# A recurrent block with two layer norms: one loop for all later blocks, no filler matmuls in it, products regrouped among the steps

## What was changed

The fillers leave every block from the third on; block 1 keeps them in four slots and block 0 in all. All blocks from 2 to 31 run in one loop. In a block the down products move to slots 2 to 4, the transpose to slot 6, and the six gate and up products, which had slots 10 to 15, go two to a slot into slots 8 to 10; the two products that shared slot 9 get slots 12 and 13, and slots 14 and 15 hold none. The bias of a block is the product of the identity and a widened bias column. The mixing product and the transpose share a bank for each parity. At the start the weights are loaded in three pieces, x in four, and the first 32 columns of block 0 are computed ahead of the rest. In the tail the two norms are interleaved in another order, the last down product has a bank of its own, and three fillers go.

```diff
+X_EARLY = 8
+X_CHUNKS = [(0, BLK), (BLK, 2 * BLK), (2 * BLK, X_EARLY * BLK),
+            (X_EARLY * BLK, SEQ * BATCH)]
 TAIL_WARM = 8
 WARM = 384
 COLS = 32
+HEAD = 32
...
-        z_bias = sb("z_bias", [D, D])
-        bs_wide, bi_wide = sb("bs_wide", [D, BLK]), sb("bi_wide", [D, BLK])
+        z_col = sb("z_col", [D, 1])
+        z_wide = sb("z_wide", [D, BLK])
+        bi_head, bs_head = sb("bi_head", [D, HEAD - BATCH]), sb("bs_head", [D, HEAD - BATCH])
+        tanh_first = sb("tanh_first", [D, BATCH])
...
-        mix_ps, x1T_ps, gate_ps, up_ps, down_ps = (
-            bank(n) for n in ("mix_ps", "x1T_ps", "gate_ps", "up_ps", "down_ps"))
+
+        mix_bank = [bank("mix_even"), bank("mix_odd")]
+        gate_ps, up_ps, down_ps = (bank(n) for n in ("gate_ps", "up_ps", "down_ps"))
         warm_ps = bank("warm_ps")
 
 
 
+        def mix(parity):
+            return mix_bank[parity][:, 0:D]
+
+        def x1T(parity):
+            return mix_bank[parity][:, D:D + BLK]
+
+        def z(k, i, parity):
+
+            at = i * BATCH
+            if isinstance(k, int) and k == 0 and i == 0:
+                return mix_bank[0][:, 0:BATCH]
+            if isinstance(k, int) and k == 0 and at < HEAD:
+                return pre[1][:, at:at + BATCH]
+            return pre[parity][:, at:at + BATCH]
+
         last_gate = [pre[0], pre[1], gate_ps]
-        last_up = [up_ps, x1T_ps, mix_ps]
-
-
-        wc_loaded, wo_loaded, ffn_loaded = sem("wc_loaded"), sem("wo_loaded"), sem("ffn_loaded")
+        last_down = warm_ps
+        last_up = [up_ps, mix_bank[0], mix_bank[1]]
...
-            sp.dma_start(wc[:], w_chain[:, :]).then_inc(wc_loaded, 16)
-            sp.dma_start(wo[:], w_out[:, :]).then_inc(wo_loaded, 16)
-            sp.wait_ge(bo_cleared, 1)
-            sp.dma_start(bo_sb[0:1, :], bo_row[:, :]).then_inc(wo_loaded, 16)
+            sp.dma_start(wc[:, D:3 * D], w_chain[:, D:3 * D]).then_inc(bwi_loaded, 16)
+            sp.dma_start(wc[:, 0:D], w_chain[:, 0:D]).then_inc(aws_loaded, 16)
+            sp.wait_ge(bwi_loaded, 16)
+            sp.wait_ge(aws_loaded, 32)
             a, b = X_CHUNKS[1]
             sp.dma_start(x_sb[:, a:b], x_t[:, a:b]).then_inc(x_loaded[1], 16)
+            sp.dma_start(wo[:], w_out[:, :]).then_inc(wo_loaded, 16)
+            sp.dma_start(bo_sb[:], bo_row[:, :]).then_inc(wo_loaded, 16)
+            a, b = X_CHUNKS[2]
+            sp.dma_start(x_sb[:, a:b], x_t[:, a:b]).then_inc(x_loaded[2], 16)
+            sp.dma_start(wgu_int[:], w_gate_up[:, :]).then_inc(ffn_loaded, 16)
+            sp.dma_start(wd_int[:], w_down[:, :]).then_inc(ffn_loaded, 16)
+            a, b = X_CHUNKS[3]
+            sp.dma_start(x_sb[:, a:b], x_t[:, a:b]).then_inc(x_loaded[3], 16)
...
+            act.wait_ge(warm_ready, 1)
+            nc.scalar.activation(tanh_first[:], warm[:, 0:BATCH], TANH)
...
-                    if ffn and 13 <= i < 13 + HT:
-                        gate_tanh(k - 1, i - 13)
+                    if ffn and 10 <= i < 10 + HT:
+                        gate_tanh(k - 1, i - 10)
...
             def pre_bias(parity):
-                mm(pre[parity][:, 0:BLK], z_bias[:], row0[:], start=False, stop=True)
+                mm(pre[parity][:, 0:BLK], ident[:], z_wide[:], start=False, stop=True)
...
-            def residual(k, first=False):
-
-                if not first:
-                    pe.wait_ge(y_ready, k)
+            def residual(k):
+
+                pe.wait_ge(y_ready, k + 1)
                 mm(down_ps[:, 0:D], x1_T[:], ident[:], start=True, stop=False)
 
-            def down(k, j, tile=0):
+            def down(k, j, tile=0, down_ps=down_ps):
                 pe.wait_ge(hid_ready, k + 1 + tile)
                 last = mm(down_ps[:, 0:D], hid[:, j, :], wd[:, j * D:(j + 1) * D],
                           start=False, stop=(j == HT - 1))
                 if j == HT - 1:
                     last.then_inc(down_ready, 1)
 
-            def period(k, parity, ffn_down=2, nxt=True):
-
-
+            def period(k, parity, down_job=True):
                 for i in range(STEPS):
                     chain_step(k, i, parity)
-                    keep_warm(WARM)
-                    if not ffn_down and 4 <= i < 8:
+                    if not down_job and 1 <= i < 5:
+                        keep_warm(WARM)
                         keep_warm(192)
                     if i == 0:
                         mix_h(1 - parity)
-                    if i == 1 and nxt:
+                    if i == 1 and down_job:
+                        residual(k - 2)
+                    if 2 <= i < 2 + HT and down_job:
+                        down(k - 2, i - 2)
+                    if i == 5:
                         pre_x(k + 1, 1 - parity)
-                    if i == 2 and nxt:
+                    if i == 6:
+                        turn_x1(k - 1, 1 - parity)
+                    if i == 7:
                         pre_prev_x(1 - parity)
-                    if i == 3 and nxt:
+                    if i == 8 and not down_job:
+                        pe.wait_ge(weights_ready, 2)
+                    if i == 8:
+                        gate(k - 1, 0)
+                        gate(k - 1, 1)
+                    if i == 9:
+                        gate(k - 1, 2)
+                        up(0)
+                    if i == 10:
+                        up(1)
+                        up(2)
+                    if i == 11:
                         pre_bias(1 - parity)
-                    if i == 4 and ffn_down:
-                        residual(k - 2, first=(ffn_down == 1))
-                    if 5 <= i < 5 + HT and ffn_down:
-                        down(k - 2, i - 5)
-                    if i == 8:
-                        turn_x1(k - 1, 1 - parity)
-                    if i == 9:
-                        mix_bias()
+                    if i == 12:
+                        mix_bias(parity)
+                    if i == 13:
                         mix_x(parity)
-                    if 10 <= i < 10 + HT:
-                        gate(k - 1, i - 10)
-                    if 13 <= i < 13 + HT:
-                        up(i - 13)
-
 
             pe.wait_ge(warm_ready, 1)
             for _ in range(6):
                 keep_warm(496)
 
 
-
-            pe.wait_ge(wc_loaded, 16)
+            pe.wait_ge(bwi_loaded, 16)
             mm(gate_ps[:, 0:D], Wi, B_T, start=True, stop=True).then_inc(products, 1)
+            pe.wait_ge(aws_loaded, 32)
             mm(up_ps[:, 0:D], Ws, A_T, start=True, stop=True).then_inc(products, 1)
-            pe.wait_ge(wide_ready, 2)
-            mm(pre[0][:, 0:BLK], B_T, bi_wide[:], start=True, stop=False)
-            mm(pre[0][:, BATCH:BLK], A_T, bs_wide[:, 0:BLK - BATCH], start=False, stop=False)
+            mm(down_ps[:, 0:1], A_T, bs_col, start=True, stop=False)
+            mm(down_ps[:, 0:1], B_T, bi_col, start=False, stop=True).then_inc(products, 1)
+
+            pe.wait_ge(head_ready, 2)
+            mm(z(0, 0, 0), B_T, bi_head[:, 0:BATCH], start=True, stop=False)
+            mm(pre[1][:, BATCH:HEAD], B_T, bi_head[:], start=True, stop=False)
+            mm(pre[1][:, BATCH:HEAD], A_T, bs_head[:], start=False, stop=False)
             pe.wait_ge(folded, 1)
             pe.wait_ge(x_loaded[0], 16)
-            mm(pre[0][:, 0:BLK], BWi_T, x_sb[:, 0:BLK], start=False, stop=False)
+            mm(z(0, 0, 0), BWi_T, x_sb[:, 0:BATCH], start=False, stop=True).then_inc(z_ready, 1)
+            mm(pre[1][:, BATCH:HEAD], BWi_T, x_sb[:, BATCH:HEAD], start=False, stop=False)
             pe.wait_ge(folded, 2)
-            mm(pre[0][:, BATCH:BLK], AWs_T, x_sb[:, 0:BLK - BATCH], start=False,
-               stop=True).then_inc(z_ready, 1)
+            mm(pre[1][:, BATCH:HEAD], AWs_T, x_sb[:, 0:HEAD - BATCH], start=False, stop=True)
 
             for i in range(1, STEPS):
                 chain_step(0, i, 0)
-                keep_warm(WARM // 2 if i in (11, 15) else WARM)
-                if i in (6, 7, 10, 12, 13, 14):
+                keep_warm(WARM)
+                if i in (8, 11, 14):
                     keep_warm(192)
                 if i == 1:
+                    mm(pre[0][:, HEAD:BLK], BWi_T, x_sb[:, HEAD:BLK], start=True, stop=False)
+                if i == 2:
+                    mm(pre[0][:, HEAD:BLK], AWs_T, x_sb[:, HEAD - BATCH:BLK - BATCH], start=False,
+                       stop=False)
+                if i == 3:
+                    pe.wait_ge(folded, 3)
+                    mm(pre[0][:, HEAD:BLK], ident[:], z_wide[:, HEAD:BLK], start=False, stop=True)
+                if i == 4:
                     pre_x(1, 1)
-                if i == 2:
+                if i == 5:
                     pre_prev_x(1)
-                if i == 3:
-                    mm(mix_ps[:, 0:D], bs_wide[:], A_T, start=True, stop=False)
-                if i == 4:
-                    mm(mix_ps[:, 0:D], bi_wide[:], B_T, start=False, stop=True).then_inc(products, 1)
-                if i == 5:
```

(168 more changed lines are left out.)

1 line of the change is left out of this document (removed).

## The program it belongs to

```python
u, sp = x @ Wi.T + bi, x @ Ws.T + bs
# for each of the 512 positions t:
state = tanh(state @ A.T + u[t] @ B.T) + sp[t]
ys[t] = state @ C.T
x1 = layernorm(x + ys @ Wo.T + bo)
g, p = x1 @ wg.T, x1 @ wu.T          # wg, wu, wd = int / 127
out = layernorm(x1 + (silu(g) * p) @ wd.T)
```

## Where the time went without the edit

| what | value |
|---|---|
| median of 3 runs | 311.36 us (310.82 to 311.55) |
| the profiled execution: time, span | 308.92 us, 307.2 us |
| PE (TensorE matmul) busy | 297.0 us, 97% |
| PEld (TensorE weight load) busy | 192.8 us, 63% |
| DVE (VectorE) busy | 191.0 us, 62% |
| ACT (ScalarE) busy | 108.4 us, 35% |
| fillers `warm_ps<-warm`, busy | 182.5 us, 2156 matmuls |
| granted TensorE clock, mean | 1.00 |

### Profiler output for the unedited kernel

One profiled execution on the slowest core, in us unless ns is written; L12 is line 12 of the kernel. 1 busy time (PEld: TensorE's weight loads), 2 busy tenths in 40 slices (PEclk: granted clock), 3 DMA queues, 4 the chain that ended last, 5 costly groups with the idle time before them and its releaser, 6 DMA issues.

```text
span 307.2 us, 24843 instructions
## 1 busy us (share of the span) xinstructions
PE 297.0 (97%) x10668; PEld 192.8 (63%) x10668; DVE 191.0 (62%) x815; ACT 108.4 (35%) x609; POOL 10.7 (3%) x40
## 2 busy tenths in 40 slices
PE   7899999999999999999999999999999999999993
PEld 4456666666666666666666666666666666666552
DVE  1234665667666666676667667666766766666675
ACT  1223333333333333333333333333333333333310
POOL 2000000000000000000000000000000000000000
PEclk9999999999999999999999999999999999999999
DMA  7300000000000000000000000000000000000000
GB/s 273 132 4 4 15 13 4 15 9 9 9 9 9 0 9 9 9 9 9 9 0 9 9 9 9 9 9 7 2 9 9 9 9 9 9 0 13 13 14 19
DMA packets 5499, 5.57 MB, mean 18 GB/s; under 512 B 609, under 2 KB 5090, under 8 KB 5346
## 3 DMA queue, kind: packets, MB, share of 16 engines
q1 hardware_dynamic: 5042, 4.46, 4.4%
q10 hardware_dynamic: 432, 0.72, 0.7%
HBM read 3.08 MB, written 2.10 MB: 17 GB/s over the span
## 4 chain that ended last, share of the span: by engine, by line
PE 94%; DVE 2%; issue 1%; DMA 1%; ACT 0%; DVEq 0%
PE warm_ps L228 30%; PE pre_even L228 16%; PE pre_odd L228 16%; PE down_ps L228 9%; PE gate_ps L228 7%; PE up_ps L228 7%; PE mix_ps L228 7%; PE x1T_ps L228 2%; DMA wc<-w_chain 1%; DVE rs L448 0%; ACT h L195 0%; DVE rs L455 0%; DVE stats L425 0%; DVE gt L486 0%; DVE mv L431 0%
## 5 line engine op out<-in xcount | busy, mean ns | idle before, releaser
L228 PE MATMUL warm_ps<-warm 128*32 128x384 bf16 (+3 forms) x2156 | 182.5, 325 | 1.3 <-DVE warm L515 1.3
L195 ACT ACTIVATE h<-pre_even 128x8 f32<-128x8 f32 x256 | 45.4, 177 | 95.2 <-PE pre_even L228 95.2
L195 ACT ACTIVATE h<-pre_odd 128x8 f32<-128x8 f32 x256 | 45.4, 177 | 89.8 <-PE pre_odd L228 89.8
L228 PEld LDWEIGHTS pre_even<-h,wc 128*32 128x32 f32 x2040 | 42.1, 108 | 43.5 <-ACT h L195 42.6
L228 PEld LDWEIGHTS pre_odd<-h,wc 128*32 128x32 f32 x2048 | 41.9, 108 | 42.8 <-ACT h L195 41.7
L228 PEld LDWEIGHTS warm_ps<-warm 128*32 128x32 bf16 x2156 | 63.7, 99 | 2.9 <-DVE warm L515 1.3
L228 PE MATMUL pre_even<-h,wc 128*32 128x8 f32 x2040 | 63.7, 186 | 1.4 <-issue 0.8
L228 PE MATMUL pre_odd<-h,wc 128*32 128x8 f32 x2048 | 63.7, 186 | 0.8 <-issue 0.3
L448 DVE SCALAR_TENSOR_TENSOR rs<-rs 128x1 f32<-128x1 f32 x192 | 42.1, 219 | 6.8
L486 DVE SCALAR_TENSOR_TENSOR gt<-th,gate_ps 128x384 f32<-128x384 f32 x31 | 17.2, 554 | 34.5 <-ACT th L201 34.5
L228 PE MATMUL down_ps<-wd,hid 128*32 128x128 f32 x768 | 37.7, 271 | 0.5 <-DVE hid L490 0.5
(11 more groups left out here) (83 smaller groups left out, 251.2 us busy)
## 6 DMA issues: line engine op xcount, KB each, us to landing
out<-y SPq DMA_DIRECT2D x32, 64.0 KB, 1.5
x_sb<-x_t SPq DMA_DIRECT2D x1, 1920.0 KB, 8.8
wgu_int<-w_gate_up ACTq DMA_DIRECT2D x1, 384.0 KB, 4.3
wc<-w_chain SPq DMA_DIRECT2D x1, 257.0 KB, 3.4
wd_int<-w_down ACTq DMA_DIRECT2D x1, 192.0 KB, 4.3
x_sb<-x_t ACTq DMA_DIRECT2D x1, 128.0 KB, 3.6
wo<-w_out SPq DMA_DIRECT2D x1, 128.0 KB
bo_sb<-bo_row SPq DMA_DIRECT2D x1, 0.5 KB
```

Of the source, the lines that this page charges most:

```text
L195: nc.scalar.activation(h[:, parity, i * BATCH:(i + 1) * BATCH], pre[parity][:, i * BATCH:(i + 1) * BATCH], TANH).then_inc(h_ready, 1)
L228: last = nc.tensor.matmul(out[c:c + COLS, :], lhsT[:, c:c + COLS], rhs, start=start, stop=stop, skip_group_check=True)
```

## On the chip

The kernel now needs 2.6% less time.

The kernel after takes 302.89 us (median, 302.44 to 303.74) against 311.09 us, a ratio of 0.9738 (95% interval 0.9712 to 0.9764): 8.2 us faster. In a later comparison it was 303.13 us against 309.86 us, 0.9787 (0.9754 to 0.9820), 6.7 us. What varies is the kernel before, whose runs lie between 307.94 and 311.55 us; its profiled execution, 308.92 us, is among its shorter ones, and that of the kernel after took 302.79 us.

What follows compares the result with a forecast made beforehand. The loop was taken as bound by the recurrence, TensorE a hair behind, with only slot 9 bound by TensorE. Gains of 4 - 0.5 + 1 + 1 + 0.5 = 6 us gave 305.3 us, between 301.5 and 310.5.

Steps and rivals of the forecast that it cites:

- the one overfull slot: Slot 9 in the loop, 0.68 us and bound by TensorE; without its filler gives back 0.13 us, 4.0 us over 31 blocks.
- the reserve of 0.5 us for the new slots: Three new pair slots, 0.52 us each without filler: should cost nothing, or 0.02 us each at worst; 0.5 subtracted in the sum.
- the start: Ahead of the loop: smaller first step and head, weights loaded in pieces, bring the first tanh (7.07) forward by about 1 us.
- less code: First block: four blocks fewer written out leave less code, gaining about 1 us.
- The other fillers: Loop slots other than 9: fillers are over before tanh has given the next state, and cost nothing.
- the strongest way to the other side: Loop without fillers: TensorE's clock falls from 2.4 to 1.2 GHz, 512 steps grow, about 372 us; chance of slower 0.22.
- a long wait in block 0: First block: a tanh waits 1.42 us instead of 0.37, losing 1.05 us, with no data late.
- The tail: After the loop: the last norm need not wait for the hidden layer, which ends some slots earlier; 0.5 us by guess.

## Afterwards

### Why the prediction was right, and which of its terms were off

The forecast was 305.3 us, 6 us faster, and the measured time is 302.89 us, 8.2 us faster in the first comparison and 6.7 us in the later one; the two traces differ by 6.1 us. The direction and most of the size were right, and the main reason given, the one overfull slot, is the one that the runs show. That the sum of 6 us meets the 6.1 us of the traces so closely is partly luck. By the parts of the two traces the overfull slot gave about 1.0 us more than forecast, the reserve of 0.5 us for the new slots was not needed and the start gave 0.6 us more, while less code gave about 0.85 us less and falls of the clock, for which the sum had no term, took 1.3 us.

**Main cause: slot 9.** The forecast read from the timeline that a step of the recurrence takes 0.55 us whatever TensorE does beside it, that only the slot with two products and a filler (slot 9, 0.68 us between two chain steps) was longer, and that dropping its filler would bring it back to 0.55 us. With that one filler taken out of the kernel before, and nothing else changed, the time fell from 309.06 to 304.74 us, ratio 0.9839 (0.9789 to 0.9890), and the steady block from 8.89 to 8.73 us, which is also the block of the whole change. This is the main cause: 4.3 of the 6.7 to 8.2 us. The term was put at 4.0 us (31 times 0.13 us) and is 5.0 us by the steady block (31 times 0.16 us): the forecast measured between two starts of a chain step, but the tanh that follows a late chain step also comes a little later, 0.71 us instead of 0.68 after the one before it. Between the first and the last tanh of the two traces it is 4.6 us, since their first blocks differ in other ways too.

**Pairs are free without a filler.** Three slots with two products each were priced at 0.52 us of TensorE's time, inside the step. In the profile they take 0.55 us, like any other, so the 0.5 us set aside for them was not needed. It is a close fit: with fillers put back in these three slots alone they took 0.66 to 0.68 us, the block 9.11 us, and the kernel 313.70 us, slower than before the change.

**The other fillers were worth nothing.** The forecast said so, and with fillers put back in the 13 other slots the kernel took 302.37 us, no different from the kernel after, with PE busy 94% of the span and not 86%. That is the net of two effects in its trace: no block of the loop at a lower clock, 1.3 us saved, and a first pass of the loop that is 1.2 us longer, for a reason that stays open. Taking 182.5 us of fillers down to 13.0 us thus bought only what the pair slots needed. The busy share of the engine said little; which wait ended last in each slot told which filler mattered.

**The clock, the strongest way to the other side, came true in part.** The forecast had either no fall or a fall throughout, with 0.13 us more per step and 372 us. In the trace the granted clock falls to 0.50 in five stretches of 3 to 4 us ahead of the tail, four of them in the loop, and comes back with no filler there. A step then takes 0.59 us and not 0.68, because a slot with one product fits the step at either level: at 150.41 a product is begun 0.13 us after its chain step, and the next chain step still starts 0.59 us after the last. A pair does not fit: in blocks 7 and 21 the lower level reached into the first slot with two products, which took 0.68 and 0.67 us from tanh to tanh. So each stretch costs 0.26 us, or 0.40 to 0.42 us where it reaches a pair, together 1.3 us in blocks 6 to 30. With fillers in the 13 slots the loop stays at 1.00, and blocks 6 to 30 are 8.73 to 8.75 us without exception; with fillers in the three pair slots alone it stays at 1.00 as well. The price of 0.13 us per step was wrong by more than a factor of two for slots with one product (0.05 us): half the growth of a product (0.26 us) was charged to every step, though such a slot still had room for most of it.

**Less code, put at 1 us, was the term that failed.** The forecast took a long wait in block 0, with no data late, as a sign that code written out costs time, and four such blocks fewer as a gain. Block 0 became 1.0 us longer, since that wait grew from 1.42 to 2.38 us of ScalarE's time. Blocks 1 to 5 became 1.95 us shorter, of which 0.8 us is the slot's filler; so the first six blocks gained about 0.15 us by all else. That written-out blocks are what costs time was not borne out: with four blocks written out again the kernel took 302.77 us, and two of those blocks took 8.73 us each, where the first pass of the loop takes 9.14 and 9.20 us. What the long wait hangs on is the large load of x: in the kernel after nearly all of it is in by 14 us, in the kernel before by 10 us, and TensorE starts again at 15.0 and 12.5 us. When this load was held back by some 8 us, the wait left block 0 and came back behind the load, 2.13 us long. A packet of the instruction queue is late with it: in the kernel after none starts between 6.3 and 12.8 us, with the load held back one starts at 9.9 us and the gap lies between 13.3 and 20.6 us, under the load in its new place. In all three kernels TensorE goes on 2.2 to 2.5 us after the late packet starts. So the load delays the fetch of code; that TensorE's wait is for that very packet fits all three traces, but the profile doesn't name the engine that a packet is for.

**Start and end.** Bringing the first tanh forward was put at 1 us and is 1.62 us between the two traces. The kernel with only slot 9 changed has the start of the kernel before and had its first tanh at 6.45 us, and kernels with the start of the kernel after had it at 5.12 to 5.46 us, so the gain is 1.0 to 1.95 us. The tail was put at 0.5 us by guess and is 0.63 us: the first norm of the tail now starts 0.73 us after the last tanh (289.00 to 289.73), since the hidden layer of the block before is done by then, and before it started 1.44 us after it (294.47 to 295.91), right behind that layer.

**What stays open.** The first comparison shows 8.2 us and the traces 6.1 us. The runs of the kernel before spread over 3.6 us and those of the kernel after over 1.5 us, and none of the longer runs of the kernel before left a trace. Why the clock falls in some blocks and not in others, though the blocks are alike, was not tried. Nor was why the first pass of the loop is longer in five of the seven traced kernels, by 0.2 to 2.0 us over its two blocks. Instruction packets still come in that pass and none in the later ones (the last starts at 41.8 us in the kernel after, near the end of block 3), but they come in the written-out blocks of 8.73 us too, so packets alone don't explain it.

### What to carry to other kernels

Price a slot by its own bound: list what must be done between two steps of a recurrence, add it up for each slot, and look for the one slot where the sum outlasts the step; one filler there cost more than all the others together. Work that keeps an engine warm is free where a slot has room and is paid in full where it has none, so before taking it out or putting it in, count the time at the lower clock from rows rather than assume a loss in proportion. When a wait has no data behind it, see what large load ends just before it, and be ready for it to move along with that load rather than vanish, as it did here.
